# One of three key-tile additions moved from an accumulating DMA to VectorE, with output scaling and splitting moved to GpSimd and ScalarE

### What is the reference?

```python
# x (16, 512, 512) float32; 16 heads of e = 32; R = 16 rotated columns of each
h = layernorm(x)
shift, scale, gate = split(silu(cond) @ mod_w + mod_b)   # one row per batch element
h = h * (scale + 1.0) + shift
q, k, v = split_heads(h @ w_qkv)
q = rope(layernorm(q, q_norm_w)); k = rope(layernorm(k, k_norm_w))
attn = softmax(q @ k.T / sqrt(e))                        # over 512 keys
o = attn @ v
x = x + (o @ w_out) * gate
```

### Which lines change?

The second of the three additions (exponentials of key tile 2) is now a VectorE addition of two 128 x 2048 operands, between the two DMAs. The scaling of the output by the inverse sums goes from VectorE to GpSimd; the high part of the scaled output goes to ScalarE, the low part to GpSimd. On VectorE the normalization and statistics of x and the first square sums move to the head of the next stage. On GpSimd both rotations now stand ahead of the last DMA, and the wait for the third modulation product ahead of the first rotations is gone, as silu's transposed copy no longer lies in `pair_part`.

```diff
-        siluT = pair_part[:, 0:2 * DT, :].rearrange("p h r -> p (h r)").rearrange("p (c b) -> p c b", c=DT)
+        siluT = gate[:, 0:DT * E].rearrange("p (c b) -> p c b", c=DT)
...
@@ scalar
+            def output_high(n):
+                b, cols = n // TT, slice((n % TT) * P, (n % TT + 1) * P)
+                act.wait_ge(o_scaled, NG * (b + 1))
+                if n > 0:
+                    act.wait_ge(y_done, n)
+                act.activation(o_hi[:], oT[:, b % 2, :, cols], ACT.Copy).then_inc(o_high, 1)
...
                 if tile(s + 6):
                     square(s + 6, 0)
+                if 0 <= s - 4 and s < LAST:
+                    output_high(s - 4)
...
@@ vector
-            def scale_o(g):
...
+            def add_third_keys(g):
+                to = probs[:, sum_buffer(g)].rearrange("p h n -> p (h n)")
+                dve.wait_ge(s_exp, 2 * (TT * g + 2) + 2)
+                dve.wait_ge(first_added, 16 * (g + 1))
+                dve.tensor_tensor(to, to, probs[:, probs_buffer(g, 2)].rearrange("p h n -> p (h n)"), ALU.add
+                                  ).then_inc(second_added, 1)
...
             for s in range(LAST + 1):
-                if s - 5 >= 0:
-                    output_parts(s - 5)
+                if s > 0 and tile(s + 6):
+                    normalize_x(s + 6)
+                if s > 0 and tile(s + 7):
+                    x_statistics(s + 7)
+                    aggregate_x(s + 7)
+                if s > 0 and tile(s + 5):
+                    square_sums(s + 5, 0)
                 if group(s + 1):
                     low_qk(s + 1, 0)
                     low_qk(s + 1, 1)
...
                 if group(s + 1):
                     maxima(s + 1, 2)
-                if s == LAST:
-                    output_parts(s - 4)
-                if s > 0:
-                    scale_o(s - 1)
+                add_third_keys(s)
...
-                if tile(s + 7):
-                    normalize_x(s + 7)
-                if tile(s + 8):
-                    x_statistics(s + 8)
-                    aggregate_x(s + 8)
                 if group(s + 1):
                     maxima(s + 1, 3)
-                if tile(s + 6):
-                    square_sums(s + 6, 0)
...
@@ gpsimd
             weight_low(0)
             weight_low(2)
             pool.wait_ge(tables_ready, 1)
-            pool.wait_ge(mod_partial, 3)
             for n in range(5):
                 rotate(n, 0)
                 rotate(n, 1)
             for s in range(LAST + 1):
                 add_keys(s, 1)
+                if s > 0:
+                    scale_o(s - 1)
                 if s - 5 >= 0:
                     add_residual(s - 5)
                 if tile(s + 5):
                     rotate(s + 5, 0)
-                add_keys(s, 2)
-                if tile(s + 5):
                     rotate(s + 5, 1)
                 if s < LAST:
                     add_keys(s, 3)
+                if s - 4 >= 0:
+                    output_low(s - 4)
             add_residual(LAST - 4)
```

More of the change, by code:

```diff
@@ L569, in _ @@
             weigh_values(LAST, 3)
-            pe.wait_ge(second_added, 16 * NS)
+            pe.wait_ge(second_added, NS)
             add_over_keys(LAST, SM[:, 0, :], (sum_buffer(LAST), probs_buffer(LAST, 3)))
@@ L686, in key_exponentials @@
                             act.wait_ge(pv_step, n - 1)
-                            act.wait_ge(second_added, 16 * g)
+                            act.wait_ge(second_added, g)
                         else:
@@ L791, in _ @@
                 key_exponentials(s, 2, 1)
+                if s == LAST:
+                    output_high(s - 4)
                 if s == 1:
@@ L953, in apply_gate @@
                 dve.tensor_tensor(to, bank, gate[:], ALU.mult).then_inc(y_gated, 1)
[L955 to L963, removed]
             def last_parts(g):
@@ L1173, in add_keys, with scale_o, output_low @@
                 else:
-                    pool.wait_ge((first_added, second_added)[t - 2], 16 * (g + 1))
+                    pool.wait_ge(second_added, g + 1)
                 pool.dma_start(probs[:, sum_buffer(g)].rearrange("p h n -> p (h n)"),
                                probs[:, probs_buffer(g, t)].rearrange("p h n -> p (h n)"), accum_op=ALU.add
-                               ).then_inc((first_added, second_added, third_added)[t - 1], 16)
+                               ).then_inc(first_added if t == 1 else third_added, 16)
+            def scale_o(g):
+                o = oT[:, (g // NG) % 2, g % NG, :]
+                pool.wait_ge(sum_ready, g + 1)
+                pool.wait_ge(o_out, g + 1)
+                pool.tensor_tensor(o, o, sum_inv[:], ALU.mult).then_inc(o_scaled, 1)
+            def output_low(n):
+                b, cols = n // TT, slice((n % TT) * P, (n % TT + 1) * P)
+                pool.wait_ge(o_high, n + 1)
+                pool.tensor_tensor(o_lo[:], oT[:, b % 2, :, cols], o_hi[:].bitcast(F32), ALU.subtract
+                                   ).then_inc(o_low, 1)
             weight_low(0)
```

### What does the profiler show before the change?

One profiled execution on the slowest core, in us unless ns is written; L12 is line 12 of the kernel. 1 busy time (PEld: TensorE's weight loads), 2 busy tenths in 40 slices (PEclk: granted clock), 3 DMA queues, 4 the chain that ended last, 5 costly groups with the idle time before them and its releaser, 6 DMA issues.

```text
span 1991.3 us, 31004 instructions
## 1 busy us (share of the span) xinstructions
PE 1683.6 (85%) x11822; PEld 978.9 (49%) x11822; DVE 1355.7 (68%) x1714; ACT 961.4 (48%) x1420; POOL 654.3 (33%) x648
## 2 busy tenths in 40 slices
PE   6578888888888889989888998988898888888777
PEld 4444455455454455555455554554455455554333
DVE  8366667677676677778677776776787677666443
ACT  3244545544444545555454554555554455554432
POOL 2433233233233333334323432332343233333111
PEclk9788999999998999999999999999999999998878
DMA  5035566666566566666666666665666667666665
GB/s 197 12 75 100 112 153 149 141 140 140 129 140 138 123 154 140 140 155 149 149 135 155 140 152 134 148 154 123 153 143 143 139 144 159 133 130 137 142 134 141
DMA packets 64512, 272.40 MB, mean 137 GB/s; under 512 B 7648, under 2 KB 7648, under 8 KB 39920
## 3 DMA queue, kind: packets, MB, share of 16 engines
q0 software_dynamic: 27504, 200.29, 51.2%
q1 hardware_dynamic: 36864, 70.14, 10.6%
HBM read 53.25 MB, written 16.88 MB: 35 GB/s over the span
## 4 chain that ended last, share of the span: by engine, by line
DMA 50%; PE 22%; DVE 11%; POOL 10%; issue 6%; ACT 0%; SPq 0%; POOLq 0%; DVEq 0%; ACTq 0%
DMA probs<-probs 49%; PE Y L321 8%; PE MB L420 4%; POOL rows L1158 4%; PE O L411 4%; DVE rows L915 3%; DVE newton L888 3%; POOL rows L1161 3%; POOL pair_part L1153 2%; PE SM L362 1%; PE SA L298 1%; DVE cst L938 1%; DMA rows<-in_L_cond_mod_w_dram 1%; DVE rstd L890 1%; PE SA L392 1%
## 5 line engine op out<-in xcount | busy, mean ns | idle before, releaser
L938 DVE TENSOR_REDUCE cst<-SM 128x2 fp32r<-128x1024 f32 x256 | 311.7, 1218 | 502.7 <-PE MB L362 502.7
L1175 POOL DMA_DIRECT2D probs<-probs x191 | 165.6, 867 | 946.4 <-ACT probs L706 490.4
L704 ACT ACTIVATE probs<-SM 128x1024 f32<-128x1024 f32 x256 | 262.4, 1025 | 400.0 <-PE SM L396 208.2
L938 DVE TENSOR_REDUCE cst<-MB 128x2 fp32r<-128x1024 f32 x256 | 311.5, 1217 | 0.0
L411 PE MATMUL O<-probs,vals 128*32 128x512 f32 x2048 | 291.0, 642 | 0.0
L706 ACT ACTIVATE probs<-SA 128x1024 f32<-128x1024 f32 x256 | 260.9, 1019 | 0.0
L308 PE MATMUL Y<-wqkv_hi,hT_hi 128*128 128x512 f32 x724 | 221.4, 428 | 1.7 <-ACT hT_hi L590 1.7
L621 ACT ACTIVATE rows<-Y 128x512 f32<-128x512 f32 x123 | 73.7, 599 | 307.6 <-PE Y L315 307.6
L362 PEld LDWEIGHTS SM<-qk_hi 32*128 32x128 f32 x512 | 53.7, 186 | 316.7 <-issue 223.1
L311 PE MATMUL Y<-wqkv_hi,hT_lo 128*128 128x512 f32 x724 | 198.8, 397 | 2.4 <-DVE hT_lo L921 2.4
L362 PE MATMUL SM<-qk_hi 32*128 32x512 f32 x512 | 131.1, 498 | 79.9 <-ACT probs L704 77.1
(11 more groups left out here) (195 smaller groups left out, 3315.5 us busy)
## 6 DMA issues: line engine op xcount, KB each, us to landing
probs<-probs POOLq DMA_DIRECT2D x191, 1024.0 KB, 7.6
xin<-in_x_dram SPq DMA_DIRECT2D x62, 256.0 KB, 7.1
xres<-in_x_dram SPq DMA_DIRECT2D x60, 256.0 KB, 2.8
out_dram<-xres SPq DMA_DIRECT2D x60, 256.0 KB, 3.7
shift_scale<-mod_rows SPq DMA_DIRECT2D x15, 512.0 KB, 7.5
gate<-mod_rows SPq DMA_DIRECT2D x16, 256.0 KB, 5.6
probs<-in_L_cond_w_qkv_dram SPq DMA_DIRECT2D x2, 1024.0 KB, 11.1
rows<-in_L_cond_mod_w_dram SPq DMA_DIRECT2D x2, 1024.0 KB, 10.9
```

What stands on the lines that cost most here:

```text
L704: act.activation(probs[:, a, 2:4, :], SM[:], ACT.Exp).then_inc(s_exp, 1)
L938: dve.tensor_reduce(heads[:, 2 * half:2 * half + 2, 0], bank[:], AX.X, ALU.max, negate=True).then_inc(max_out, 1)
L1175: pool.dma_start(probs[:, sum_buffer(g)].rearrange("p h n -> p (h n)"), probs[:, probs_buffer(g, t)].rearrange("p h n -> p (h n)"), accum_ ...
```

### How fast was the old version?

| | before |
|---|---|
| median of 3 runs | 1987.04 us (1984.98 to 1989.1) |
| profiled execution, its own time | 1993.06 us |
| its span in the trace | 1991.3 us |
| TensorE matmul busy | 1683.6 us (85%) |
| VectorE busy | 1355.7 us (68%) |
| ScalarE busy | 961.4 us (48%) |
| GpSimd busy | 654.3 us (33%) |
| chain that ended last, DMA `probs<-probs` | 49% of the span |
| accumulating DMAs | 191 of 1024 KB, 7.6 us from issue to landing |
| mean granted TensorE clock | 0.956 |

### Did it help?

The kernel now needs 6.2% less time.

| | before | after |
|---|---|---|
| median | 1986.01 us (1977.87 to 1989.1) | 1868.5 us (1848.55 to 1876.68) |
| ratio, 95% interval | | 0.9381 (0.9299 to 0.9462) |
| span of the profiled execution | 1991.3 us | 1864.3 us |
| TensorE / VectorE busy | 1683.6 / 1355.7 us | 1664.3 / 1398.6 us |
| ScalarE / GpSimd busy | 961.4 / 654.3 us | 987.6 / 844.9 us |

The account below looks back on a forecast made before the run. The prediction took the steady 28 us stage to be DMA-bound through its chain of additions, with TensorE close behind. Its terms, 155 - 70 + 12, gave about 97 us saved, so 1890 us, range 1835 to 1950.

Parts of the forecast that it names:

- TensorE's waits for the DMA and for the fourth maxima: Steady stages: TensorE's direct wait for the DMA, 97.9 us, and for the last maxima, 56.8 us, together 155 us, saved.
- The last DMA would start 4.5 us earlier in the stage: End of the chain of additions: last DMA, behind both rotations, starts near 1025 in place of 1029.57, 4.5 us earlier.
- The VectorE addition would take 2.4 us: 128 x 2048 addition replacing a 7.6 us DMA: 2.4 us, estimated from a 128 x 1024 product's 1.24 us.
- The low parts of q and k would come late: VectorE's x normalization, statistics and square sums, some 4.4 us, stand ahead; TensorE waits about 1.2 us a stage, 70 us.
- The early first rotations give 12 us: Before the first stage: TensorE waits 15.8 us for rotations GpSimd was kept from starting; 12 us taken back.
- VectorE's trade of 1.8 us of output work for the addition: VectorE's stage: about 1.8 us of output work is exchanged for the 2.4 us addition, which changes little.
- The way to the other side: VectorE's stage becomes the loop; every stage loses 0.5 us, time ends near 2020 us; chance of slower 0.09.

### Why was the prediction right in its cause, and which step failed?

The forecast was 1890 us (1835 to 1950), faster; measured were 1868.5 us, ratio 0.9381 (0.9299 to 0.9462). The main cause is the one it named: the second of three accumulating DMAs left the chain that closed the stage. With that one addition put back as a DMA, and every other part of the change kept, the kernel took 1970.38 us, 102 of the 118 us gone, and DMA made 57% of the chain that ended last, against 10% in the changed kernel.

Term by term:

- **TensorE's waits for the DMA and for the fourth maxima, 155 us in all, would go.** They went from 97.9 to 8.5 and from 56.8 to 20.5 us, so 126 of 155: a wait was taken to vanish in full. Left out of the sum were the score products of the next group, which wait for ScalarE's exponentials, and these for the DMAs that free their buffers. The first wait went from 77.1 to 29.5 us, the second from 191.8 to 13.0 us: the DMA's price was read from the waits that name it, and not from those behind them.
- **The last DMA would start 4.5 us earlier in the stage.** In the stage looked at it started 14.53 us behind the first one in place of 18.06, so 3.5 us earlier. The VectorE addition had ended at 1026.35 us; the DMA went out at 1029.96 us, when GpSimd was through with both rotations.
- **The VectorE addition would take 2.4 us.** It took 2.36 us in the mean (151.0 us over 64), and waited for the first DMA for only 15.4 us in the whole run.
- **The low parts of q and k would come late, 1.2 us a stage, 70 us.** TensorE waited 77.0 us for them. With normalization and statistics moved out of their way, and nothing else changed, the kernel took 1768.87 us. The full price was thus 100 us, for the waits also lowered TensorE's clock (a granted 0.66 over the 5 us behind one wait of 2.1 us, and a fall behind 15 of 31 waits of about that length) and cost 28 us of slower products. The prediction had no such term.
- **The early first rotations give 12 us.** Alone they gave 11 us (1973.23 against 1984.35 us, ratio 0.9932, 0.9897 to 0.9968).
- **VectorE's trade of 1.8 us of output work for the addition "changes little".** This step failed: it went by one engine's total. The addition alone, without the new order and without the offloading, made the kernel slower: 2073.37 us, ratio 1.0436. VectorE was busy for 74% of the time there and was no limit as a sum. But the addition stood in one row with scaling, normalization and statistics between the third and the fourth maxima, and TensorE waited 220.5 us for the fourth. With VectorE's old order alone put back, the changed kernel took 1941.97 us; with scaling and splitting of the output kept on VectorE (and the late rotations, 11 us) 1931.34 us. So the two moves are what lets the saved DMA pay, while without the saved DMA they pay nothing that is clear of the noise (1970.38 us with them, 1973.23 us without them, both with the early rotations).

The way to the other side that the prediction gave was VectorE's stage as the loop, with late low parts, an addition that waits for the first DMA, and GpSimd and VectorE slowing each other, near 2020 us. Parts of it are in the changed kernel (the 77.0 us, and the slowed steps below), but they did not outweigh the saved DMA. The addition alone was slower than that, 2073.37 us, but by another wait, the one for the fourth maxima.

That the central value came out only 21.5 us high is partly luck. The sum gave too much for the waits that would go (29 us) and too little for the low parts (7 us); against that it left out the score products (48 us) and the shorter busy time of TensorE (19 us). The stage that the prediction read, 28.0 us long, was a short one too, as a stage took 29.0 us in the mean, but no term of the sum hangs on it.

### What carries over to other kernels?

When work leaves a chain of DMAs for an engine with room, ask between which two of that engine's results it will stand and who waits for the later one; the engine's busy share does not tell. Then move what nobody waits for out of that stretch, to where the engine sits idle: here the same four instructions of a stage cost 100 us over the run ahead of the low parts and nothing visible behind the second square sums. A part of a change that is worth nothing alone can be worth 50 to 70 us beside another, so undo parts from the changed kernel as well as adding them to the old one.

### What did the runs show of the hardware?

VectorE and GpSimd stretched each other. A GpSimd addition of 128 x 256 took 0.74 us where nothing held it up and 2.79 us where it started 0.08 us behind VectorE's 2.28 us addition. The timelines of the changed kernel, GpSimd and then VectorE:

```profile
1024.15 2.79 POOL L1158 TENSOR_TENSOR rows<-rows,pair_part 128x256 f32<-128x256 f32 x1
...
1029.28 0.74 POOL L1158 TENSOR_TENSOR rows<-rows,pair_part 128x256 f32<-128x256 f32 x1
```

```profile
1024.07 2.28 DVE L956 TENSOR_TENSOR probs<-probs 128x2048 f32<-128x2048 f32 x1
...
1029.24 1.33 DVE L916 SCALAR_TENSOR_TENSOR xin<-xin,stats,shift_scale 128x512 f32<-128x512 f32 x1
1030.61 2.10 DVE L919 SCALAR_TENSOR_TENSOR xin<-xin,rstd,shift_scale 128x512 f32<-128x512 f32 x1
```

The GpSimd instruction ends at 1026.94, 0.59 us behind the end of VectorE's (1026.35), as if it had done its work only then. In the other direction GpSimd's second addition above runs to 1030.02 us in its usual 0.74 us, and VectorE's step of 1029.24 us ends 0.55 us behind it. The two normalization steps took 1.33 and 2.10 us beside GpSimd's work, and where they had been moved, in the same form, 0.74 and 0.75 us:

```profile
1013.50 0.74 DVE L916 SCALAR_TENSOR_TENSOR xin<-xin,stats,shift_scale 128x512 f32<-128x512 f32 x1
1014.28 0.75 DVE L919 SCALAR_TENSOR_TENSOR xin<-xin,rstd,shift_scale 128x512 f32<-128x512 f32 x1
```

So these two steps were 1.9 us longer in the stretch for which TensorE waits, and VectorE's busy time fell from 1398.6 to 1337.6 us by the move alone. The Trainium skill ("SBUF — State Buffer", SBUF: two separate sides) says that the two engines share a port pair as an exclusive lock and not as a split of bandwidth, held for the whole instruction; the pair of 2.28 and 2.79 us above agrees with that. The maxima, which VectorE reads from PSUM, kept their 1.22 us in the mean.

TensorE's clock did not fall behind every wait of the same length. In the changed kernel the granted clock fell behind 15 of 31 waits of 1.9 to 2.2 us; with only the addition moved to VectorE it fell behind all 48 waits of 1.9 to 4.8 us, most of them 3.6 us (both counted between 200 and 1700 us).
